# A new order of steps for one early-fusion kernel, and image 0's expert sums through the shared ring of PSUM banks

## The chip, the cores and the metric

The kernel runs on one core of one Trainium2 chip. The metric is the time of one execution in device microseconds (us); a kernel's time is the median of its runs. Engines are named PE (matmul), DVE (vector), ACT (scalar), POOL (GpSimd) and SP (which issues DMAs).

## The reference, cut to what matters

Two images of 256 tokens plus 32 text tokens (288 tokens, 192 features) go through a tokenizer and then two layers. Layer 0 is a second-order Taylor linear attention, then an expert chosen per image (one of three). Layer 1 is an attention with 12 heads that keeps only the largest scores of each row, then a mixture of eight experts, of which each token takes two.

```python
h = tok(x, ...)                                  # image tokens, then the text tokens behind them
h = h + taylor_attention(layernorm(h), ...)      # layer 0
h = h + one_expert_of_three(layernorm(h), ...)
h = h + top_k_attention(layernorm(h), ...)       # layer 1: scores below the row's threshold are dropped
z = gelu(einsum('bsh,ehd->bsed', x, down_w) + down_b)
expert_out = einsum('bsed,edh->bseh', z, up_w)
moe_out = einsum('bseh,bse->bsh', expert_out, sparse)
return layer_norm(x + moe_out, gamma, beta)
```

## The kernel before, in words

Everything is in SBUF in float32; tokens are tiled as 128, 128 and 32 rows, and both images are written out separately. The order of the work is a hand-over list, `PLAN`: 589 steps such as `scores0.0.1` or `tile.3.5.2`. Each engine's program walks the same list and issues only its own part of a step, so the list fixes the order on every engine, and the engines meet through semaphores. A step that an engine has to wait for holds up all that stands behind it on that engine.

The steps that matter here, with b the image and i = 3b + g one of six groups of four heads (nine score tiles of 128 rows):

- `qk.L.b.j`: one of six query/key products of layer L (PE, L917; DVE or ACT copies it out). `v.L.b`, `proj.L.b` (L928): values, output projection. On POOL the step `v.1.b` also prepares the spreads.
- `scores0`, `weigh0`, `values0`, `y_copy`, `y_norm`, `turn_att`: layer 0's attention in three groups of heads (PE L950, ACT L687, DVE L1353, PE L967, ACT L728, PE L977 and DVE, PE L894). `stats`, `norm`, `turn`: a layer norm and its transposes.
- `route0.b`, `gate0.b`, `up0.b.f` (L1000), `down0.b.c` (L1014), `add0.b`: the expert of layer 0, whose weights SP loads once `route0` knows which one it is.
- `part.i`: the scores of a group, copied out by DVE (L1456). `spread1.b`: their spreads. For each row of scores the kernel then looks for the threshold: three counting passes (`tile.i.1` to `tile.i.3`) in which ACT counts seven or nine tiles (L737) and DVE the rest; after a pass POOL narrows the bracket (`leave.i.k`, nine small instructions to L569) and DVE makes the next guess (`enter.i.k+1`, L1465 to L1471). `tile.i.4` marks what is near (DVE L1476, POOL or DVE subtract L602/L1490, DVE MAX8 L1498), `pick.i` takes the threshold, and `found.i`/`hits.i`, with a check on DVE at `enter.i.5`, confirm it.
- `tile.i.5.t` and `drain.i`: exponentials (ACT L708), mask (DVE L1531), transposes (PE L1060), copies (ACT L716), products with the values (PE L1079).
- `gate1`, `logits1`, `route1`: layer 1's router. `z.b.e` (PE L1111, ACT gelu L756) and `up1.b.e` (PE L1127) are the two products of expert e; `add1.b.e` (DVE L1587) adds its output, weighted, to a sum; `finish.b` is the last norm.

PSUM has eight banks. Five (0 to 4) are a ring: each result takes the next bank in the order of the list, and PE waits until the result five places earlier has been copied out (`bank`, L804). Banks 5 and 6 collect the attentions' values (`y_bank`). Image 0's expert sums of layer 1, and image 1's of layer 0, use fixed places (`token_out`, bank 7 and a part of bank 5):

```python
if b == 0:
    pe.wait_ge(*((sem("out1_added"), 2 * e) if e else (sem("down_added"), 2)))
for part in range(2):
    p = bank("up1", b, e, part) if b else token_out[part]
```

So in image 0 `up1.0.e` can start only when DVE has done `add1.0.e-1`. Image 1's sums (`up1.1.e`) already use the ring.

Of the kernel before, what the change touches and what calls it, by code (L numbers as in the profile page):

```python
# [116 lines left out]
tile.1.3.0-2 enter.2.1 tile.2.1.0-1 qk.1.1.3-5 enter.3.0 v.1.1 tile.2.1.2-8 leave.2.1 tile.1.3.3-7 part.3.0.4 part.3.4.4 part.3.8.1 enter.2.2  # L117
tile.2.2.0-2 tile.0.4.5-6 spread1.1 leave.3.0 tile.1.3.8 leave.1.3 tile.0.4.7 enter.4.0 part.4.0.4 part.4.4.4 tile.2.2.3-8 leave.2.2 enter.3.1
tile.3.1.0-4 tile.0.4.8 next8.0.7-8 pick.0 found.0 hits.0 enter.0.5 tile.0.5.0 enter.1.4 tile.1.4.0-1 tile.0.5.1-2 tile.1.4.2-3 tile.0.5.3-5
tile.1.4.4-5 tile.0.5.6-8 drain.0.9-11 leave.0.5 y_copy.1.0.0 enter.2.3 tile.1.4.6-8 next8.1.7-8 pick.1 found.1 hits.1 enter.1.5 tile.1.5.0  # L120
tile.2.3.0-5 part.4.8.1 leave.4.0 enter.5.0 part.5.0.4 part.5.4.4 part.5.8.1 leave.5.0 tile.3.1.5-8 leave.3.1 enter.4.1 tile.4.1.0-3 tile.1.5.1-2
tile.2.3.6-8 leave.2.3 tile.4.1.4-7 tile.1.5.3-8 drain.1.9 enter.2.4 tile.2.4.0-4 tile.4.1.8 leave.4.1 enter.5.1 tile.5.1.0-8 leave.5.1 drain.1.10-11
enter.3.2 tile.3.2.0 tile.2.4.5-6 y_norm.1.0.0 tile.2.4.7 leave.1.5 y_copy.1.0.1 y_norm.1.0.1 tile.3.2.1-8 tile.2.4.8 leave.3.2 enter.3.3 tile.3.3.0-8
leave.3.3 enter.4.2 tile.4.2.0-2 next8.2.7-8 pick.2 found.2 hits.2 enter.2.5 tile.2.5.0-2 enter.3.4 tile.3.4.0-2 tile.2.5.3-7 tile.3.4.3-4 tile.2.5.8
# [81 lines left out]
def fusion_program(nc, a, out):  # L206
# [3 lines left out]
    with ctx:  # L210
# [187 lines left out]
        def outputs_made(eng, n):  # L398

            b, e = divmod(n, E1)  # L400
            if b == 0:
                eng.wait_ge(sem("out1_ready"), 2 * (e + 1))
            else:
                filled(eng, "up1", b, e, 1)
# [1394 lines left out]
```

## Time and profile before

| | |
|---|---|
| runs of the kernel before | 404.26, 404.29 and 401.15 us; median 404.26 |
| the profiled execution | 400.94 us, span 399.0 us |
| busy in the span | PE 297.4 (75%), DVE 249.9 (63%), ACT 195.8 (49%), POOL 122.5 us (31%) |
| mean granted TensorE clock | 0.822 of full speed |

### The profile page before, as it was taken

What the parts mean: (1) busy time and instruction counts of PE and PEld (TensorE: products, weight loads), DVE (VectorE), ACT (ScalarE), POOL (GpSimd) and SP (SyncE); (2) the same over time, 40 slices, a digit from 0 to 9 for tenths busy, and PEclk for the clock granted to TensorE, in tenths of its full rate; (3) what the DMA queues carried; (4) which work ended last, traced back from release to release, by engine and by line L of the source; (5) the groups of instructions that cost most, each with busy time, mean ns of one, the idle gap of its engine ahead of it and who ended that gap; (6) DMA issues with size and microseconds to landing.
All of it is one profiled execution on the core that took longest, in us unless ns stands there. A gap on an engine that the chain in (4) does not pass through costs nothing.

```text
span 399.0 us, 6395 instructions
## 1 busy us (share of the span) xinstructions
PE 297.4 (75%) x1998; PEld 216.5 (54%) x1998; DVE 249.9 (63%) x863; ACT 195.8 (49%) x526; POOL 122.5 (31%) x292
## 2 busy tenths in 40 slices
...
GB/s 209 59 83 179 0 0 3 0 118 3 2 0 2 120 0 2 2 0 2 1 0 2 2 2 1 0 164 155 0 2 0 3 1 2 2 0 24 0 0 22
...
## 3 DMA queue, kind: packets, MB, share of 16 engines
...
## 4 chain that ended last, share of the span: by engine, by line
PE 46%; DVE 25%; ACT 10%; issue 9%; POOL 8%; DMA 1%; DVEq 1%; POOLq 0%; SPq 0%; ACTq 0%
PE banks L1127 6%; PE banks L1111 6%; ACT signs L737 5%; PE banks L917 5%; PE banks L928 4%; PE banks L1000 3%; DVE work L1476 3%; DVE below L1498 3%; DVE ps L1531 3%; PE banks L1040 2%; PE banks L950 2%; ACT sq L687 2%; PE banks L1014 2%; DVE score_store L1456 1%; PE banks L894 1%
## 5 line engine op out<-in xcount | busy, mean ns | idle before, releaser
L737 ACT ACTIVATE signs<-score_store,bracket 128x288 bf16<-128x288 f32 x138 | 71.7, 522 | 26.1 <-DVE bracket L1469 15.8
L593 POOL TENSOR_SCALAR var<-moments 128x3 f32<-128x3 f32 x10 | 3.0, 297 | 158.2 <-DVE moments L1289 158.1
L1060 PE MATMUL banks<-ident,ps 128*128 128x128 f32 x162 | 34.8, 362 | 18.6 <-DVE ps L1531 18.5
L602 POOL TENSOR_TENSOR work<-score_store,work 128x288 f32<-128x288 f32 x36 | 27.2, 762 | 44.4 <-DVE work L1476 44.0
L1060 PEld LDWEIGHTS banks<-ident,ps 128*128 128x128 f32 x162 | 23.8, 182 | 30.1 <-DVE ps L1531 26.6
L1127 PE MATMUL banks<-score_store,zT 128*128 128x192 f32 (+1 forms) x192 | 36.6, 335 | 2.4 <-DVE xhat L1587 2.4
L1531 DVE SCALAR_TENSOR_TENSOR ps<-score_store,thr,es 128x288 f32<-128x288 f32 x54 | 27.9, 539 | 16.1 <-ACT es L708 13.3
L716 ACT ACTIVATE psT<-banks 128x384 f32<-128x384 f32 x54 | 25.8, 487 | 20.1 <-PE banks L1060 19.9
L1127 PEld LDWEIGHTS banks<-score_store,zT 128*128 128x128 f32 (+1 forms) x192 | 26.2, 163 | 10.9 <-issue 8.6
L1111 PE MATMUL banks<-xT,score_store 128*128 128x288 f32 x128 | 32.0, 408 | 0.0
L917 PE MATMUL banks<-xT,w_qk 128*128 128x288 f32 x96 | 27.9, 451 | 1.7 <-DVE xT L1323 1.7
L1587 DVE SCALAR_TENSOR_TENSOR xhat<-banks,w,xhat 128x192 f32<-128x192 f32 (+1 forms) x48 | 17.0, 407 | 17.9 <-PE banks L1127 17.7
L1476 DVE TENSOR_SCALAR_CACHE_REDUCE work<-score_store,bracket 128x288 f32<-128x288 f32 x54 | 27.2, 510 | 1.5
L756 ACT ACTIVATE zT<-banks,b_z 128x288 f32<-128x288 f32 x32 | 16.0, 501 | 24.6 <-PE banks L1111 24.6
L1111 PEld LDWEIGHTS banks<-xT,score_store 128*128 128x128 f32 x128 | 24.1, 190 | 7.3 <-issue 0.9
L708 ACT ACTIVATE es<-score_store,nbias 128x288 f32<-128x288 f32 x54 | 27.8, 528 | 0.0
L1498 DVE MAX8 below<-work 128x8 f32<-128x288 f32 x54 | 24.2, 455 | 3.8 <-POOL work L602 3.7
L737 ACT ACTIVATION_READ_ACCUMULATOR signs<-score_store,bracket 128x1 f32 x138 | 25.9, 188 | 0.0
L917 PEld LDWEIGHTS banks<-xT,w_qk 128*128 128x128 f32 x96 | 20.0, 213 | 8.8 <-issue 3.1
L1456 DVE TENSOR_SCALAR_CACHE_REDUCE score_store<-banks 128x289 f32<-128x289 f32 x54 | 21.2, 453 | 3.7 <-PE banks L1040 2.1
L1040 PE MATMUL banks<-keys,queries 32*128 32x289 f32 x96 | 18.5, 597 | 3.3 <-DVE score_store L1456 2.0
L687 ACT ACTIVATE sq<-banks,ones_col 128x480 f32<-128x480 f32 x24 | 13.9, 661 | 10.3 <-PE banks L950 10.3
...
## 6 DMA issues: line engine op xcount, KB each, us to landing
...
```

Source lines behind the costliest of these rows:

```text
L602: pool.tensor_tensor(w, scores[:, i // NG, (i % NG) * GT + t, 0:T], w, ALU.subtract).then_inc(sem("pool_subs"), 1)
L708: act.activation(es[:, n % PR, :], scores[:, b, at, 0:T], ACT.Exp, scale=1.0 / TINY, bias=nbias[:, b, at:at + 1]).then_inc(sem("es_ready"), 1)
L716: out_of(act.activation(psT[:, n % PTR, :], p[:, 0:TP], ACT.Copy), "pt", i, t)
L737: act.activation(signs[:, n % 2, :], scores[:, b, at, 0:T], ACT.Sign, scale=-1.0, bias=bracket[:, b, 0, 0, at:at + 1], accum_out=bracket[: ...
L917: mm = pe.matmul(p[:, 0:T], w_qk[i][:, kc, j, :], xT[:, b, kc, 0:T], start=(kc == 0), stop=(kc == 1))
L1040: mm = pe.matmul(p[:, 0:T + 1], queries[r:r + 32, b, g, at:at + P], keys[r:r + 32, b, g, 0:T + 1], start=True, stop=True, tile_position=(r ...
L1060: mm = pe.transpose(p[:, kc * P:(kc + 1) * P], ps[:, n % PR, kc * P:(kc + 1) * P], ident[:])
L1111: mm = pe.matmul(p[:, 0:T], w_z[:, e, kc, f * P:(f + 1) * P], xT[:, b, kc, 0:T], start=(kc == 0), stop=(kc == 1))
L1127: mm = pe.matmul(p[0:m, at:at + D], zT[:, n % ZG, f, c * P:c * P + m], w_u[:, e, f, :], start=(f == 0), stop=(f == 1))
L1476: return dve.tensor_scalar(marks, tile_row(i, t), bracket[:, b, 0, 0, at:at + 1], -AIM, ALU.is_ge, ALU.add, accum_out=bracket[:, b, 0, 1, ...
L1498: step(dve.max(below[:, (i % NG) * GT + t, 0:8], work[:, n % WORK, :]))
L1531: dve.scalar_tensor_tensor(ps[:, n % PR, 0:T], tile_row(i, t), thr[:, i // NG, at:at + 1], es[:, n % PR, :], ALU.is_ge, ALU.mult).then_inc ...
```

## The change

`PLAN` is replaced by a list with the same 589 steps in another order. In the code, `token_out` becomes `down_out` (bank 6 and a part of bank 5) and serves only image 1's layer-0 expert; image 0's `up1` takes two places of the ring for each expert, as image 1's does, and `add1` gives them back. A wait on `down_added` goes to PE's first use of bank 6 for the values of layer 1. Sixteen more results pass through the ring (331 places where there were 315).

```diff
-RING = 5
+RING_BANKS = (0, 1, 2, 3, 4)
+RING = len(RING_BANKS)
...
-        elif (name, args[0]) == ("up1", 1):
+        elif name == "up1":
             keys += [(name, *args, part) for part in range(2)]
...
-        token_out = [banks[:, 7, 0:2 * D], banks[0:TXT, 5, 0:D]]
+        down_out = [banks[:, 6, 0:2 * D], banks[0:TXT, 5, 0:D]]
...
                     for part in range(2):
                         emptied(pe, "v", 1, b, part)
+                    if b == 0:
+                        pe.wait_ge(sem("down_added"), 2)
...
-                if b == 0:
-
-                    pe.wait_ge(*((sem("out1_added"), 2 * e) if e else (sem("down_added"), 2)))
                 for part in range(2):
-                    p = bank("up1", b, e, part) if b else token_out[part]
+                    p = bank("up1", b, e, part)
...
-                    if b:
-                        full(mm, "up1", b, e, part)
-                    else:
-                        mm.then_inc(sem("out1_ready"), 1)
+                    full(mm, "up1", b, e, part)
...
-                    if b:
-                        out_of(ins, "up1", b, e, part)
-                    else:
-                        ins.then_inc(sem("out1_added"), 1)
+                    out_of(ins, "up1", b, e, part)
...
-image stats.0.0 norm.0.0 stats.0.1 turn.0.0 norm.0.1 qk.0.0.0-5 scores0.0.0 v.0.0 scores0.0.1 weigh0.0.0 turn.0.1 values0.0.0 y_copy.0.0.0 weigh0.0.1
-scores0.0.2 weigh0.0.2 qk.0.1.0 y_norm.0.0.0 values0.0.1 y_copy.0.0.1 values0.0.2 y_norm.0.0.1 y_copy.0.0.2 y_norm.0.0.2 turn_att.0.0 proj.0.0
-stats.1.0 qk.0.1.1-5 norm.1.0 token_sum.1.0 turn.1.0 route0.0 v.0.1 gate0.0 scores0.1.0-1 weigh0.1.0 values0.1.0 y_copy.0.1.0 weigh0.1.1 scores0.1.2
-weigh0.1.2 y_norm.0.1.0 up0.0.0-5 down0.0.0-2 add0.0 stats.2.0 norm.2.0 values0.1.1 y_copy.0.1.1 values0.1.2 y_norm.0.1.1 y_copy.0.1.2 y_norm.0.1.2
-turn.2.0 turn_att.0.1 proj.0.1 stats.1.1 norm.1.1 qk.1.0.0-5 enter.0.0 token_sum.1.1 route0.1 turn.1.1 part.0.0.4 spread1.0 part.0.4.4 part.0.8.1
-v.1.0 leave.0.0 enter.1.0 part.1.0.4 part.1.4.4 part.1.8.1 leave.1.0 enter.0.1 tile.0.1.0-6 up0.1.0-5 down0.1.0-2 tile.0.1.7-8 leave.0.1 enter.0.2
-tile.0.2.0-2 enter.1.1 tile.0.2.3-8 leave.0.2 tile.1.1.0-8 leave.1.1 enter.0.3 tile.0.3.0-8 leave.0.3 enter.2.0 part.2.0.4 gate0.1 add0.1 stats.2.1
-enter.1.2 tile.1.2.0-3 part.2.4.4 part.2.8.1 leave.2.0 tile.1.2.4-8 leave.1.2 norm.2.1 turn.2.1 qk.1.1.0-2 enter.0.4 tile.0.4.0-4 enter.1.3
...
-y_copy.1.1.0 y_norm.1.1.0 up1.0.1 tile.5.3.0-8 leave.5.3 tile.4.5.2 add1.0.1 tile.4.5.3 up1.0.2 add1.0.2 tile.4.5.4-8 drain.4.9-11 leave.4.5
-y_copy.1.1.1 enter.5.4 tile.5.4.0-7 up1.0.3 add1.0.3 z.0.4-7 tile.5.4.8 next8.5.7-8 pick.5 found.5 up1.0.4 hits.5 enter.5.5 tile.5.5.0-8 drain.5.9-11
-leave.5.5 add1.0.4 y_norm.1.1.1 y_copy.1.1.2 y_norm.1.1.2 turn_att.1.1 proj.1.1 stats.3.1 up1.0.5 add1.0.5 up1.0.6 norm.3.1 turn.3.1 gate1.1 add1.0.6
-up1.0.7 add1.0.7 finish.0 z.1.0-3 logits1.1 route1.1 up1.1.0 add1.1.0 up1.1.1 add1.1.1 up1.1.2 add1.1.2 up1.1.3 add1.1.3 z.1.4-7 up1.1.4 add1.1.4
...
+image stats.0.0 norm.0.0 stats.0.1 turn.0.0 norm.0.1 qk.0.0.0-5 scores0.0.0 v.0.0 weigh0.0.0 turn.0.1 scores0.0.1 weigh0.0.1 values0.0.0 qk.0.1.0
+y_copy.0.0.0 y_norm.0.0.0 scores0.0.2 weigh0.0.2 values0.0.1 qk.0.1.1-2 y_copy.0.0.1 y_norm.0.0.1 values0.0.2 y_copy.0.0.2 qk.0.1.3-4 y_norm.0.0.2
+turn_att.0.0 qk.0.1.5 proj.0.0 stats.1.0 norm.1.0 scores0.1.0 v.0.1 turn.1.0 token_sum.1.0 route0.0 scores0.1.1 weigh0.1.0 values0.1.0 y_copy.0.1.0
+scores0.1.2 y_norm.0.1.0 up0.0.0-5 weigh0.1.1-2 values0.1.1 y_copy.0.1.1 values0.1.2 y_norm.0.1.1 down0.0.0 gate0.0 y_copy.0.1.2 y_norm.0.1.2
+down0.0.1-2 add0.0 stats.2.0 turn_att.0.1 norm.2.0 proj.0.1 turn.2.0 stats.1.1 norm.1.1 qk.1.0.0-5 token_sum.1.1 turn.1.1 route0.1 enter.0.0 v.1.0
+part.0.0.4 spread1.0 part.0.4.4 part.0.8.1 leave.0.0 enter.1.0 part.1.0.4 part.1.4.4 part.1.8.1 leave.1.0 enter.2.0 enter.0.1 tile.0.1.0-6 up0.1.0-5
+tile.0.1.7-8 leave.0.1 enter.0.2 tile.0.2.0-8 leave.0.2 gate0.1 part.2.0.4 enter.1.1 tile.1.1.0-8 leave.1.1 enter.0.3 down0.1.0-2 add0.1 stats.2.1
+part.2.4.4 tile.0.3.0-8 leave.0.3 enter.1.2 tile.1.2.0-3 norm.2.1 part.2.8.1 enter.0.4 tile.1.2.4 turn.2.1 leave.2.0 tile.0.4.0-2 enter.2.1
+tile.1.2.5-8 leave.1.2 tile.2.1.0 tile.0.4.3-4 qk.1.1.0-5 tile.0.4.5 enter.1.3 tile.2.1.1 v.1.1 tile.0.4.6 tile.0.4.7 tile.2.1.2-4 tile.2.1.5-8
...
+enter.2.4 tile.2.4.0 tile.1.5.6 tile.1.5.7-8 drain.1.9-10 enter.3.2 tile.3.2.0-7 drain.1.11 tile.2.4.1-7 y_norm.1.0.0 tile.2.4.8 next8.2.7 leave.1.5
+y_copy.1.0.1 y_norm.1.0.1 tile.3.2.8 enter.5.1 tile.5.1.0-6 leave.3.2 enter.3.3 tile.3.3.0-8 leave.3.3 next8.2.8 pick.2 found.2 enter.4.2 tile.5.1.7-8
...
+add1.0.0 up1.0.1 add1.0.1 up1.0.2 tile.4.5.3-4 enter.5.4 tile.5.4.0 add1.0.2 up1.0.3 tile.4.5.5-6 tile.5.4.1-2 add1.0.3 tile.4.5.7-8 drain.4.9-11
+leave.4.5 y_copy.1.1.1 z.0.4-6 tile.5.4.3-8 next8.5.7-8 pick.5 found.5 hits.5 enter.5.5 tile.5.5.0 z.0.7 up1.0.4 add1.0.4 tile.5.5.1-4 tile.5.5.5-8
+y_norm.1.1.1 drain.5.9-11 leave.5.5 y_copy.1.1.2 y_norm.1.1.2 up1.0.5 add1.0.5 turn_att.1.1 proj.1.1 stats.3.1 norm.3.1 up1.0.6 add1.0.6 up1.0.7
+add1.0.7 turn.3.1 finish.0 gate1.1 z.1.0-3 logits1.1 route1.1 up1.1.0 add1.1.0 up1.1.1 add1.1.1 up1.1.2 add1.1.2 up1.1.3 add1.1.3 z.1.4-7 up1.1.4
...
```

## Rows read from the trace of the kernel before

**Rows 1.** Windows by stage: length; PE, PEld, DVE, ACT, POOL busy; PEclk; DMA share, GB/s.

```profile
45.00:128.00 83.00, 70.23 (x562) 52.91 (x562) 41.33 (x121) 28.35 (x56) 9.15 (x16) 0.93 0.06 15
128.00:169.00 41.00, 32.54 (x160) 23.21 (x160) 21.35 (x100) 25.39 (x89) 13.14 (x52) 0.79 0.10 30
169.00:252.00 83.00, 47.51 (x319) 33.29 (x318) 66.98 (x252) 57.24 (x185) 43.12 (x122) 0.62 0.00 1
252.00:340.00 88.00, 67.48 (x575) 48.93 (x574) 66.19 (x225) 60.67 (x154) 26.56 (x58) 0.86 0.14 37
```

**Rows 2.** The same view, cut where the granted clock changes.

```profile
181.80:284.20 102.40, 56.74 (x420) 39.65 (x423) 78.41 (x290) 72.69 (x231) 43.98 (x127) 0.58 0.12 32
284.20:391.00 106.80, 94.70 (x671) 70.14 (x664) 66.63 (x233) 51.45 (x109) 19.36 (x38) 1.00 0.01 3
```

**Rows 3.** Timeline of PE in layer 0.

```profile
71.24 2.31 PE L928 MATMUL banks<-w_o,attT 96*128 96x192 f32 x12 [0.69 <-ACT attT L667]
73.47 5.12 PE L917 MATMUL banks<-xT,w_qk 128*128 128x288 f32 x20
...
94.11 6.06 PE L1000 MATMUL banks<-xT,score_store 128*128 128x288 f32 x24 [0.34 <-ACT sq L687]
...
118.62 6.09 PE L917 MATMUL banks<-xT,w_qk 128*128 128x288 f32 x24
```

**Rows 4.** Timeline of ACT: first tile of group 0's first and second count.

```profile
137.79 0.53 ACT L737 ACTIVATE signs<-score_store,bracket 128x288 bf16<-128x288 f32 x1 [9.26 <-POOL bracket L537]
...
148.70 0.52 ACT L737 ACTIVATE signs<-score_store,bracket 128x288 bf16<-128x288 f32 x1
```

**Rows 5.** Timeline of DVE: group 0's third and fourth guess.

```profile
156.26 0.21 DVE L1465 RECIPROCAL diff<-diff 128x9 f32<-128x9 f32 x1 [7.64 <-POOL diff L569]
...
167.61 0.55 DVE L1323 COPY xT<-banks 96x384 f32<-96x384 f32 x1 [1.61 <-PE banks L894]
168.09 0.20 DVE L1465 RECIPROCAL diff<-diff 128x9 f32<-128x9 f32 x1
```

**Rows 6.** Timeline of PE: products of `qk.1.1`, transposes and values of group 0.

```profile
168.43 7.59 PE L917 MATMUL banks<-xT,w_qk 128*128 128x288 f32 x24 [0.85 <-DVE xT L1323]
...
204.15 2.51 PE L1060 MATMUL banks<-ident,ps 128*128 128x128 f32 x9 [1.62 <-DVE ps L1531]
206.59 1.51 PE L1079 MATMUL banks<-psT,vals 128*32 128x128 f32 x24
```

**Rows 7.** Timeline of DVE before group 2's probabilities.

```profile
244.78 0.21 DVE L1465 RECIPROCAL diff<-diff 128x9 f32<-128x9 f32 x1 [2.29 <-POOL diff L569]
...
251.18 1.43 DVE L1531 SCALAR_TENSOR_TENSOR ps<-score_store,thr,es 128x288 f32<-128x288 f32 x3 [2.15 <-ACT es L708]
```

**Rows 8.** Timeline of all engines around the probabilities of group 5.

```profile
329.09 2.33 PE L1127 MATMUL banks<-score_store,zT 128*128 128x192 f32 x12
...
329.47 1.28 ACT L708 ACT_TABLE_LOAD   x1
...
330.77 1.39 ACT L708 ACTIVATE es<-score_store,nbias 128x288 f32<-128x288 f32 x3
331.34 1.38 DVE L1531 SCALAR_TENSOR_TENSOR ps<-score_store,thr,es 128x288 f32<-128x288 f32 x3 [1.95 <-ACT es L708]
...
334.82 0.55 PE L1060 MATMUL banks<-ident,ps 128*128 128x128 f32 x3 [0.25 <-DVE ps L1531]
...
337.45 0.52 DVE L1531 SCALAR_TENSOR_TENSOR ps<-score_store,thr,es 128x288 f32<-128x288 f32 x1 [0.28 <-ACT es L708]
...
337.88 1.05 DVE L1587 SCALAR_TENSOR_TENSOR xhat<-banks,w,xhat 128x192 f32<-128x192 f32 x3
```

**Rows 9.** Timeline of PE in the tail.

```profile
342.25 0.83 PE L894 MATMUL banks<-ident,att 128*96 128x128 f32 x6 [1.12 <-DVE att L1381]
...
356.14 8.03 PE L1111 MATMUL banks<-xT,score_store 128*128 128x288 f32 x32
```

**Rows 10.** Groups by line (page): the experts' second products.

```profile
L1127 PE MATMUL banks<-score_store,zT 128*128 128x192 f32 (+1 forms) x192 | 36.6, 335 | 2.4 <-DVE xhat L1587 2.4
```

More of the change, by code:

```diff
@@ L117 @@
[L117 to L124, printed above, removed]
@@ L125 @@
-drain.2.9 tile.3.4.5-8 next8.3.7 tile.4.2.3-7 drain.2.10-11 leave.2.5 y_copy.1.0.2 y_norm.1.0.2 tile.4.2.8 leave.4.2 enter.5.2 tile.5.2.0-1 enter.4.3
-tile.4.3.0-3 next8.3.8 pick.3 found.3 hits.3 enter.3.5 tile.3.5.0 turn_att.1.0 proj.1.0 stats.3.0 tile.5.2.2-6 tile.4.3.4-5 tile.3.5.1-2 tile.4.3.6-8
-tile.3.5.3-6 leave.4.3 enter.4.4 tile.3.5.7-8 drain.3.9 tile.4.4.0 norm.3.0 tile.5.2.7-8 leave.5.2 drain.3.10 tile.4.4.1-2 turn.3.0 gate1.0 z.0.0-3
-enter.5.3 tile.4.4.3-8 next8.4.7-8 pick.4 found.4 hits.4 drain.3.11 leave.3.5 enter.4.5 tile.4.5.0 logits1.0 route1.0 up1.0.0 add1.0.0 tile.4.5.1
@@ new lines @@
+part.2.4.4 tile.0.3.0-8 leave.0.3 enter.1.2 tile.1.2.0-3 norm.2.1 part.2.8.1 enter.0.4 tile.1.2.4 turn.2.1 leave.2.0 tile.0.4.0-2 enter.2.1
+tile.1.2.5-8 leave.1.2 tile.2.1.0 tile.0.4.3-4 qk.1.1.0-5 tile.0.4.5 enter.1.3 tile.2.1.1 v.1.1 tile.0.4.6 tile.0.4.7 tile.2.1.2-4 tile.2.1.5-8
+leave.2.1 tile.1.3.0-7 tile.0.4.8 enter.3.0 part.3.0.4 spread1.1 enter.2.2 tile.2.2.0 next8.0.7-8 pick.0 part.3.4.4 part.3.8.1 found.0 hits.0
+tile.1.3.8 leave.1.3 enter.0.5 tile.0.5.0 leave.3.0 enter.4.0 part.4.0.4 tile.0.5.1 tile.2.2.1-8 leave.2.2 tile.0.5.2-3 enter.1.4 tile.1.4.0-1
@@ new lines @@
+tile.0.5.4 tile.0.5.5-6 tile.1.4.2 enter.3.1 tile.1.4.3 tile.0.5.7-8 tile.3.1.0 enter.2.3 tile.1.4.4-8 tile.3.1.1-3 drain.0.9-11 leave.0.5
+y_copy.1.0.0 part.4.4.4 part.4.8.1 leave.4.0 next8.1.7-8 pick.1 found.1 hits.1 enter.1.5 tile.1.5.0 tile.2.3.0 enter.5.0 part.5.0.4 tile.1.5.1
+tile.3.1.4-8 leave.3.1 tile.2.3.1-6 tile.2.3.7-8 leave.2.3 part.5.4.4 part.5.8.1 leave.5.0 tile.1.5.2 enter.4.1 tile.4.1.0-8 leave.4.1 tile.1.5.3-5
+enter.2.4 tile.2.4.0 tile.1.5.6 tile.1.5.7-8 drain.1.9-10 enter.3.2 tile.3.2.0-7 drain.1.11 tile.2.4.1-7 y_norm.1.0.0 tile.2.4.8 next8.2.7 leave.1.5
@@ new lines @@
+y_copy.1.0.1 y_norm.1.0.1 tile.3.2.8 enter.5.1 tile.5.1.0-6 leave.3.2 enter.3.3 tile.3.3.0-8 leave.3.3 next8.2.8 pick.2 found.2 enter.4.2 tile.5.1.7-8
+leave.5.1 hits.2 enter.2.5 tile.2.5.0-2 enter.3.4 tile.2.5.3-4 tile.3.4.0-1 tile.2.5.5-6 tile.4.2.0-1 tile.3.4.2-3 tile.2.5.7-8 drain.2.9 tile.3.4.4-8
+tile.4.2.2-4 drain.2.10-11 leave.2.5 y_copy.1.0.2 y_norm.1.0.2 tile.4.2.5-6 tile.4.2.7-8 leave.4.2 enter.5.2 tile.5.2.0-8 leave.5.2 next8.3.7-8 pick.3
+found.3 hits.3 turn_att.1.0 enter.4.3 tile.4.3.0 enter.3.5 tile.3.5.0 tile.4.3.1-3 proj.1.0 stats.3.0 tile.3.5.1 tile.4.3.4-8 leave.4.3 tile.3.5.2
```

32 lines of the change are left out of this document (11 added, 21 removed).

## The prediction, made before the change was run

> **What bounds the kernel now.** I read four views in this order. The windows by stage come first [rows 1]: no engine is full anywhere between 45 and 340 us. In layer 0 (45 to 128) PE is busy 70.2 of 83.0 us and DVE half the time, so this stage is PE with holes of 12.8 us. In the first counting passes (128 to 169) nothing is over 80%: this is a chain of hops between ACT, POOL and DVE. From 169 to 340 DVE leads with 67.0 of 83 and 66.2 of 88 us, so 16.0 and 21.8 us of DVE holes are all that an order of steps can win there. Second comes the granted clock [rows 2]: PE is at 1.2 GHz for most of 181.8 to 284.2 us (0.58 on average) and at 2.4 GHz from 284.2 to 391.0. Third, the timeline, for the holes themselves: what ended each and what stood behind it [rows 3 to 8]. Last, the tail after the last attention [rows 9]: image 1's experts, PE at full clock without holes. That part, some 43 us from 356.1 to the end at 399.0, has the same order in both lists, and I move it as a block.
>
> So the question is how much earlier `z.1.0`, at 356.14 us before, can start. The new list has the same work on each engine (two table loads apart, below), hence I followed both lists step by step and asked at each checkpoint which wait now ends last. Where PE's price depends on the clock, I took the price at the clock of the same stretch before.
>
> **Layer 0.** Before, `qk.0.1.1-5` (5.12 us of PE) stands behind `proj.0.0` and PE is through with both at 78.6 us [rows 3]. The new list puts the five into the attention of image 0. Three waits stay there: `scores0.0.1` now waits until ACT has copied `turn.0.1` out of the ring (about 1.0 us), `scores0.0.2` until DVE, behind a mask, has copied `qk.0.1.0` (0.3), and `turn_att.0.0` for its norm (0.9). By my sum `proj.0.0` ends at 77.1 with all six products done, which is 1.5 us better. Then `scores0.1.0` and `v.0.1` fill the wait for the layer norm, which the products filled before, so that image 1's squares are made while PE turns the norm. `up0.0.0` follows at 90.0 where it was at 94.1 [rows 3]: another 2.6. The move brings `route0.0` about 3 us later than before and with it SP's weight loads; they now land just ahead of `up0.0.0`, so this load is late next. If it came 2 us later, 2 us of the lead would go. From there both lists do the same PE work to the end of `qk.1.0`; I get 120.3 for 124.7 [rows 3]. Lead: 1.5 + 2.6 + 0.3 = **4.4 us** of the 12.8 that PE had free.
>
> **First counting passes.** `v.1.0` (2.9 us on PE) now stands ahead of `part.0`, and not between `part.0` and `part.1`. ACT's first count starts at about 134.6 for 137.8, its second (behind image 1's gelus) at 143.0 for 148.7 [rows 4]: a lead of 5.7. DVE's largest hole, 7.64 us before the third guess of group 0 [rows 5], shrinks to 4 us, since `gate0.1` and `part.2.0.4` stand ahead of that guess; `add0.1`, `stats.2.1` and `part.2.4.4` follow in the gap before its count. DVE's fourth guess therefore has only `norm.2.1` and one tile ahead of it, and the 1.61 us wait for `turn.2.1` comes behind it. I get 160.0 for 168.1 [rows 5]: lead **8 us**. What is queued behind the new waits: `tile.0.3.7-8` and so POOL's `leave.0.3` behind `add0.1`, which waits for PE's `down0.1` (8 us of products from 144 on). POOL is free 4 us earlier than before even so.
>
> **From there to group 2.** All six `qk.1.1` products now come before DVE's `tile.0.4.5` and `enter.1.3`. At half clock, 7.59 us as before [rows 6], PE ends them at 168.3 and DVE waits 1.3 us for them: a new wait, which full clock would save. Against it, two waits of DVE should go: 2.29 us for POOL before group 3's guess and most of the 2.15 us for the exponentials of group 2 [rows 7]; counts of groups 1 to 5 and copies of scores fill DVE where it waited for brackets. By the walk DVE does 30 us of work between the first mask of group 1 and that of group 2 nearly without a hole, and the first mask of group 2 falls at 238 for 251.2 [rows 7]: lead **13 us**. This is the term that I trust least.
>
> **Groups 3 to 5.** Here the walk gains one more microsecond: the first mask of group 5 at 317.3 for 331.3 [rows 8]. Then part is given back. The list puts `z.0.7`, `up1.0.4` and `add1.0.4` between the first and the second mask of group 5. ACT had one table load there, 1.28 us, between gelu and exponential [rows 8]; now it goes exponential, gelu, exponential, which is two loads more, 2.6 us. After them the pipeline takes 6.1 us from the second to the last mask as before, and I get 326.9 for 337.97: lead **11 us**. At most 0.7 of `add1.0.4`'s 1.05 us, which before stood after the last mask [rows 8], adds to this.
>
> On these loads the trace shows 1.28 us and the exponential 0.02 us behind the load's end [rows 8]. The Trainium skill, page "ScalarE: Activation LUTs", section "What ACT_TABLE_LOAD costs", gives 1283 ns for the load and some 1380 ns more for a drain, 2.66 us for a switch; by it the two would cost 5.3 us and the lead would be 8. The trace bears out the first part and shows no drain there.
>
> **The ring.** Before, PE waits 2.4 us in all for earlier sums in 192 instructions [rows 10], which bounds what the ring can win by itself. Its cost: five transposes of groups 4 and 5 now take banks that `add1.0.0` to `add1.0.4` must give back first. In the walk DVE is through with four of these in time; the fifth is in the 11 us above. Unhidden, each costs DVE's 1.05 us to PE's 2.33 us [rows 8], so the edit lies between -2.4 and +5 to +12 us. I take 0, near the lower end, because the adds stand just ahead of the masks that need them. The new wait on `down_added` is met 30 us early.
>
> **The tail.** `up1.0.5` (2.3 us) stands ahead of `turn_att.1.1`, which was ready at 342.25 [rows 9]: 1.3 us lost. `up1.0.6-7` are done while DVE and POOL make the last norm, so that `up1.0.7` no longer stands between `gate1.1` and `z.1.0`: 1.9 us won. `z.1.0` starts at 344.6 for 356.14 [rows 9].
>
> **The sum.** 4.4 + 3.6 + 5 + 1 - 3 + 0.6 = 11.6 us. A walk of this kind leaves out the hops between some 200 steps, and every error makes it longer; I take off 3 us, an estimate at 0.015 us a step, and forecast a lead of 8.5 us. The profiled execution took 400.94 us (span 399.0), so the sum gives 392.4; the median of the runs lies 3.3 us higher, which gives 395.8. I predict 394.5 us.
>
> **The rivals.** *PE becomes the bound of the probabilities.* The list is tight where PE needs DVE and ACT within a tile. At half clock a tile costs PE 2.51/3 = 0.84 us of transposes, at full clock 0.55 [rows 6, 8], and half a group's values 1.51 us; nine tiles and two such halves are 10.5 us of PE, at full clock some 7. If the masks of groups 0 to 3 have to wait for PE, each group costs 3.5 to 4 us. Two groups use up the lead; with all four (14 to 16 us) the kernel is at 410 to 412 us, slower than before. For it: PEclk 0.58 [rows 2] and nothing in the list that raises it. Against: DVE and ACT, not PE, had the larger share of that stretch (78.4 and 72.7 of 102.4 us, PE 56.7). The Trainium skill, "TensorE: Matmul & The Clock Gate", section "What's actually happening", says that the slow clock is the default and that activity releases it; the rows agree. Chance 0.11.
>
> *The lead is used up by DVE's waits.* The 5 us between the fourth guess and group 2 rest on DVE without holes. If its share stays at the 78% of [rows 1], that term goes, and with the ring's +5 and a late weight load of 2 us the kernel is at 400.5 to 405: no difference. Chance 0.17.
>
> *PE's clock rises.* If the denser list brings the middle to 2.4 GHz, the wait for `qk.1.1` goes and 1 to 1.5 us in each of four groups: 7 us more, 387 us. Chance 0.08.
>
> *The ring overlaps nothing.* `add1.0.e` still follows `up1.0.e` closely on DVE, so the sums would run as before; the time is that of the list alone, within 2.4 us of the forecast. It is inside the range, and I count it there. My forecast has 0.64.
>
> **How the numbers follow.** Range: the full walk on the lower base, 389, less a risen clock for part of it, gives 388; the upper end takes in the lost DVE term and the ring's cost, 404. Faster by over 1% (below 400.2 us; 1% is about what a measurement of this kernel tells from no change): 0.64 + 0.08 = 0.72. Within 1%: 0.17. Slower: 0.11.
>
> **What would show it.** `qk.1.0` over near 121 us; the second count of group 0 starting near 143; its fourth guess at 160 to 162; the first mask of group 2 before 242; 14 table loads for 12, two of them around `z.0.7`; `z.1.0` at 345 to 348, and the 43 us behind it unchanged. I am wrong if the transposes' idle time is put down to ACT's copies and DVE's masks to PE in groups 0 to 3, if DVE's idle time between 160 and 240 stays at 20%, or if the first gelus wait for weights.

## The result, and the profile after

The changed kernel takes **382.98 us** (median of 380.0, 382.56, 383.4 and 386.13) against 404.27 for the kernel before: a ratio of 0.9498, interval 0.9433 to 0.9562. The prediction was 394.5 (388 to 404): right in direction, below its range in time. The profiled execution took 380.0 us, span 378.2, at a mean granted clock of 0.826. Ratios leave out executions in a second, slower state, in which the records show a lower granted clock; medians are of all runs. The kernel before ran beside every experiment, and its median moved from 401.1 to 407.3 us from one set of runs to another, so a difference of a few us between medians counts here only where a trace shows it.

The windows by stage of the changed kernel, against [rows 1], with three further windows for the clock:

```profile
45.00:124.00 79.00, 69.63 (x570) 53.52 (x570) 41.38 (x123) 28.77 (x56) 9.94 (x16) 0.93 0.06 16
124.00:155.00 31.00, 26.53 (x150) 18.84 (x150) 19.43 (x93) 22.29 (x78) 11.13 (x44) 0.94 0.13 39
155.00:232.00 77.00, 47.94 (x320) 32.37 (x318) 66.35 (x255) 57.70 (x189) 41.86 (x115) 0.66 0.01 1
232.00:320.00 88.00, 69.70 (x551) 51.66 (x555) 67.49 (x229) 64.86 (x164) 30.70 (x73) 0.80 0.15 37
...
119.00:126.40 7.40, 7.40 (x57) 5.76 (x55) 5.75 (x24) 2.16 (x4) 3.88 (x6) 1.00 0.04 4
126.40:136.60 10.20, 10.20 (x56) 7.60 (x56) 7.28 (x39) 5.48 (x17) 2.76 (x12) 1.00 0.37 114
...
156.00:267.00 111.00, 69.64 (x485) 47.84 (x486) 91.72 (x335) 83.98 (x269) 59.09 (x161) 0.64 0.12 30
```

Layer 0 is 4 us shorter, the first counting passes 10, and the third window 6 (83 to 77): DVE does the same 66 us of work there with 10.7 us of holes for 16.0. The timeline gives the steps; its rows answer to [rows 3 to 9]:

```profile
74.35 2.23 PE L926 MATMUL banks<-w_o,attT 96*128 96x192 f32 x12
...
91.05 6.06 PE L998 MATMUL banks<-xT,score_store 128*128 128x288 f32 x24 [0.36 <-ACT sq L685]
...
114.43 6.06 PE L915 MATMUL banks<-xT,w_qk 128*128 128x288 f32 x24 [0.85 <-DVE xT L1317]
...
131.09 0.54 ACT L735 ACTIVATE signs<-score_store,bracket 128x288 bf16<-128x288 f32 x1 [6.72 <-POOL bracket L535]
...
139.29 0.52 ACT L735 ACTIVATE signs<-score_store,bracket 128x288 bf16<-128x288 f32 x1
...
155.19 0.21 DVE L1459 RECIPROCAL diff<-diff 128x9 f32<-128x9 f32 x1 [0.96 <-POOL diff L567]
...
153.91 1.51 PE L892 MATMUL banks<-ident,xhat 128*96 128x128 f32 x6 [4.47 <-DVE xhat L1311]
...
156.76 8.35 PE L915 MATMUL banks<-xT,w_qk 128*128 128x288 f32 x24 [1.34 <-DVE xT L1317]
...
163.21 0.52 DVE L1331 TENSOR_SCALAR keys<-banks,b_qk 128x288 f32<-128x288 f32 x1 [2.39 <-PE banks L915]
...
232.21 1.38 DVE L1525 SCALAR_TENSOR_TENSOR ps<-score_store,thr,es 128x288 f32<-128x288 f32 x3 [0.96 <-ACT es L706]
...
282.90 6.76 PE L1124 MATMUL banks<-score_store,zT 128*128 128x192 f32 x36
...
306.61 0.54 ACT L706 ACTIVATE es<-score_store,nbias 128x288 f32<-128x288 f32 x1
...
307.16 1.28 ACT L754 ACT_TABLE_LOAD   x1
307.17 0.52 DVE L1525 SCALAR_TENSOR_TENSOR ps<-score_store,thr,es 128x288 f32<-128x288 f32 x1 [2.10 <-ACT es L706]
...
309.36 1.28 ACT L706 ACT_TABLE_LOAD   x1
310.66 0.96 ACT L706 ACTIVATE es<-score_store,nbias 128x288 f32<-128x288 f32 x2
311.22 0.95 DVE L1525 SCALAR_TENSOR_TENSOR ps<-score_store,thr,es 128x288 f32<-128x288 f32 x2 [1.70 <-ACT es L706]
...
323.54 0.86 PE L892 MATMUL banks<-ident,att 128*96 128x128 f32 x6
...
327.33 4.60 PE L1124 MATMUL banks<-score_store,zT 128*128 128x192 f32 x24
...
335.46 7.92 PE L1111 MATMUL banks<-xT,score_store 128*128 128x288 f32 x32
```

`proj.0.0` ends at 76.6, `up0.0.0` starts at 91.05 and waits for no weights, `qk.1.0` ends at 120.5: layer 0 as walked. The counts of group 0 start at 131.1 and 139.3 and the fourth guess at 155.2: 3.5 to 4.8 us earlier than walked. DVE meets the new wait for `qk.1.1` (2.39 us; the walk had 1.3). `z.1.0` starts at 335.46, 20.7 us ahead of before, and the 42.7 us behind it are as they were. Between the first and the second mask of group 5 the two added table loads stand as foreseen; the exponential follows the load after 0.02 us.

The page's group of the experts' second products, against [rows 10]:

```profile
L1124 PE MATMUL banks<-score_store,zT 128*128 128x192 f32 (+1 forms) x192 | 36.3, 334 | 0.5 <-DVE xhat L1581 0.5
```

PE's waits for earlier sums went from 2.4 to 0.5 us. That looks like 2 us; the experiments show that it is more.

In the sum of the prediction, stretch by stretch (us; run 8, below, has the same steps up to `z.0.7`):

| stretch | before | walk | changed kernel | run 8 |
|---|---|---|---|---|
| start to end of `qk.1.0` | 124.7 | 120.3 | 120.5 | 119.4 |
| to the fourth guess of group 0 | 43.4 | 39.7 | 34.7 | 38.4 |
| to the first mask of group 2 | 83.1 | 78.0 | 77.0 | 77.5 |
| to the first mask of group 5 | 80.2 | 79.3 | 75.0 | 76.6 |
| to the end of its last mask | 6.6 | 9.6 | 10.3 | 7.2 |
| to `z.1.0` | 18.2 | 17.7 | 18.0 | 16.6 |

So the walk was 9.1 us too long, 5.0 of it in the first counting passes and 4.3 between groups 2 and 5; and nothing measured stands for the 3 us taken off for hops.

### The profile page after: what moved, and what is told of

The parts are those of the page before. It is cut to its first block and busy times, and to the rows that moved or that the text cites. A ratio compares the mean times of both kernels' runs of the same rounds, so it can differ in the third digit from the quotient of the medians.

```text
span 378.2 us, 6402 instructions
## 1 busy us (share of the span) xinstructions
PE 293.9 (78%) x1998; PEld 214.8 (57%) x1998; DVE 248.9 (66%) x863; ACT 197.8 (52%) x528; POOL 123.5 (33%) x292
## 5 line engine op out<-in xcount | busy, mean ns | idle before, releaser
L1058 PE MATMUL banks<-ident,ps 128*128 128x128 f32 x162 | 37.4, 382 | 17.9 <-DVE ps L1525 17.8
L1058 PEld LDWEIGHTS banks<-ident,ps 128*128 128x128 f32 x162 | 26.1, 195 | 30.5 <-DVE ps L1525 26.7
L714 ACT ACTIVATE psT<-banks 128x384 f32<-128x384 f32 x54 | 25.8, 484 | 21.3 <-PE banks L1058 21.1
L915 PE MATMUL banks<-xT,w_qk 128*128 128x288 f32 x96 | 28.9, 459 | 3.0 <-DVE xT L1317 3.0
L1450 DVE TENSOR_SCALAR_CACHE_REDUCE score_store<-banks 128x289 f32<-128x289 f32 x54 | 21.3, 453 | 1.3 <-PE banks L1038 1.3
L1038 PE MATMUL banks<-keys,queries 32*128 32x289 f32 x96 | 17.6, 557 | 3.3 <-DVE score_store L1450 1.7
L685 ACT ACTIVATE sq<-banks,ones_col 128x480 f32<-128x480 f32 x24 | 13.9, 661 | 10.2 <-PE banks L948 10.2
```

What stands on the lines that cost most here:

```text
L714: out_of(act.activation(psT[:, n % PTR, :], p[:, 0:TP], ACT.Copy), "pt", i, t)
L915: mm = pe.matmul(p[:, 0:T], w_qk[i][:, kc, j, :], xT[:, b, kc, 0:T], start=(kc == 0), stop=(kc == 1))
L1058: mm = pe.transpose(p[:, kc * P:(kc + 1) * P], ps[:, n % PR, kc * P:(kc + 1) * P], ident[:])
L1450: out_of(dve.tensor_scalar(scores[:, b, at, 0:T + 1], p[:, 0:T + 1], 1.0, None, ALU.mult, ALU.max, accum_out=smax[:, b, at:at + 1]), "s1", ...
```

## The experiments

### Which part of the new list wins what

Runs 3 to 6 take the new order only as far as one step and then before's order, with before's code (sums in fixed places); run 7 is the other half. Run n is the one whose label begins with e and n. The lines where the lists join (+ stands for the new order):

```diff
@@ run 3 @@
+down0.0.1-2 add0.0 stats.2.0 turn_att.0.1 norm.2.0 proj.0.1 turn.2.0 stats.1.1 norm.1.1 qk.1.0.0-5
 enter.0.0 token_sum.1.1 route0.1 turn.1.1 part.0.0.4 spread1.0 part.0.4.4 part.0.8.1 v.1.0
@@ run 4 @@
+v.1.0 part.0.0.4 spread1.0 part.0.4.4 part.0.8.1 leave.0.0 enter.1.0 part.1.0.4 part.1.4.4 part.1.8.1
 leave.1.0 enter.0.1 tile.0.1.0-6 up0.1.0-5 down0.1.0-2
@@ run 5 @@
+norm.2.1 part.2.8.1 enter.0.4 tile.1.2.4 turn.2.1 leave.2.0
 tile.1.2.5-8 leave.1.2 qk.1.1.0-2 tile.0.4.0-4
@@ run 6 @@
+next8.2.8 pick.2 found.2 enter.4.2 tile.5.1.7-8 leave.5.1 hits.2
 tile.4.2.0-2 enter.2.5 tile.2.5.0-2 enter.3.4 tile.3.4.0-2
@@ run 7 @@
 v.1.0 leave.0.0 enter.1.0 part.1.0.4 part.1.4.4 part.1.8.1
+leave.1.0 enter.2.0 enter.0.1 tile.0.1.0-6 up0.1.0-5 tile.0.1.7-8
```

> The new order up to the end of qk.1.0 alone (the first 82 steps are the same set in both lists), then the order of before; the code of before. My forecast's term: PE through with qk.1.0 4.2 us earlier, and all of it kept, 0.988 to 0.991 of before. Theory of the clock (the further lead in the first counting passes comes from PE staying at 2.4 GHz where it fell to 1.2 GHz at 127 us, and that hangs on v.1.0 standing ahead of part.0): still a fall of the clock near 123 us here, and no more than 4 to 5 us in all. Rival (the denser layer 0 is what keeps the clock): no fall before the counts, 7 to 9 us, 0.978 to 0.983.

> The new order up to part.1.8.1 alone (the first 96 steps, again the same set), so v.1.0 stands ahead of part.0 and tiles 0 to 6 of the first count behind part.1; then the order of before, with its code. Theory of the clock: PE at 2.4 GHz through the copies of the first scores, the first count 6 to 7 us earlier and 8 to 9 us in all, 0.977 to 0.981 of before. Rival (the lead of the passes is worth nothing without the new order behind them, since DVE then waits elsewhere): 0.985 to 0.99, as without the moved v.1.0.

> New order up to the fourth guess of group 0 (enter.0.4), the order of before from there on, sums in their fixed places. The changed kernel leads by 12.9 us at that step. If each stretch of the new order keeps what it wins (theory), this kernel takes 404.3 - 12 = 392 us (390 to 394.5), as much as the whole list with fixed sums (392.5). If the old order behind it runs into waits of its own, as it did when only the first 82 steps were new (lead 2.5 us, time 0.0), the time is 397 to 401 us (rival).

> New order up to the counts of group 2 (hits.2), the order of before for what follows, sums in their fixed places. The changed kernel leads by 17.8 us at the first mask of group 3. Theory: 404.3 - 17 = 387 us (385 to 390), so less than the whole new list with fixed sums (392.5), whose loss lies in group 4, where products wait for sums. Rival: the fixed places cost the same with either order behind them, or the lead is used up in groups 3 to 5: 391 us or more.

> The complement of the fourth run: before's order to part.1.8.1, the new order and the ring from there. The changed kernel had a lead of 9.4 us at this step, of 20.7 at z.1.0. Theory (leads add): 383 + 9 = 392 us (390 to 394). Rival (the early lead is mostly waiting room that the later order doesn't need): 383 to 388 us.

Measured: 402.02, 394.62, 395.46, 388.76 and 393.71 us. Layer 0 alone brings at most 2.3 us (ratio 1.000, interval 0.9952 to 1.0047); in its profile the lead of 2.5 us at the end of `qk.1.0`, short of the 4.2 expected and to be kept, is lost in the two stretches in which PE's clock falls and did not before (299.5 to 306.4 and 343.9 to 350.7 us). With the order to `part.1.8.1` it is 9.7 us against a median of 404.3 (its ratio lies between the two expectations), and the complement, run 7, has 10.6: together 20.3 of the 21.3. The theory of run 7 gave 390 to 394 and held, and its rival (383 to 388) fell. How well the leads add is less sure: by the ratios, run 4 has 0.9838 (0.9679 to 0.9997) and run 7 0.9843 (0.9767 to 0.9919), together 3.2% of the 5.0%.

Run 5 lies between the two expectations and shows nothing beyond run 4: from the fourth guess to the first mask of group 2 it needs 86.1 us, where before needs 83.1 and the changed kernel 77.0, so the new order to the fourth guess pays only with what follows it. Run 6 held too (388.8, expected 385 to 390): with fixed sums, *half* the list is faster than the whole (392.5, run 1 below). In their profiles that difference does not lie between the masks of groups 2 and 5, where its expectation put it (81.0 and 81.6 us, next section): run 1 has a fall of the clock in the first passes that run 6 has not (38.3 for 34.7 us to the fourth guess) and the two table loads (9.9 for 6.6 us in group 5's masks).

### The ring and the order of groups 3 to 5

Run 1 is the new list with before's code, run 2 before's list with the ring (`add1.0.4` behind `tile.5.5.0`, as the ring needs it), run 16 the list of run 6 with the ring, and run 11 the changed kernel with a sixth bank.

```diff
@@ run 1: before's code, the new PLAN; runs 2 and 16: the changed code, and @@
-up1.0.4 hits.5 enter.5.5 tile.5.5.0-8 drain.5.9-11 leave.5.5 add1.0.4
+up1.0.4 hits.5 enter.5.5 tile.5.5.0 add1.0.4 tile.5.5.1-8 drain.5.9-11 leave.5.5
@@ run 11 @@
-RING_BANKS = (0, 1, 2, 3, 4)
+RING_BANKS = (0, 1, 2, 3, 4, 7)
```

> The new list with the code of before: image 0's expert sums stay in their fixed places, so up1.0.e waits for add1.0.e-1. Theory (the list alone makes the gain, the ring at most the 2.4 us that PE waited for sums): 0.950 to 0.956 of before, some 382 to 386 us. Rival (the ring is what lets the list work, because up1.0.5 to up1.0.7 now overlap with the norm): the lead at z.1.0 falls by two additions of 1.05 us and their hops for each of three experts, 4 us or more, and the kernel is at 0.96 or above.

> The list of before with image 0's sums in the ring; add1.0.4 is moved from behind the last mask of group 5 to just behind the first, since the ring's places would otherwise never come free. Theory (the ring by itself brings nothing): 0.995 to 1.005 of before. Rival (PE's waits for sums were on the path): 0.99 or less. If the transposes have to wait for banks: above 1.005.

> The sixth run (new order to hits.2, then before's order) with the ring, and add1.0.4 one place earlier, behind tile.5.5.0, as the ring needs it. It completes a square: behind the same first half, groups 3 to 5 in the old order with fixed sums took 388.8 us, in the new order with fixed sums 392.5 and in the new order with the ring 383.0. Theory (the ring wins nothing by itself; it lets products stand close to one another, which only the new order of groups 3 to 5 does): 388 to 390.5 us, as with before's list, where it took 405.2 for 404.3. Rival (the ring wins by itself once the front half is faster): 383.5 to 386 us.

> The changed kernel with bank 7, which it leaves unused, as a sixth bank of the ring. If waits for banks still cost something (PE shows 0.5 us idle before the image 0 products in groups 4 and 5, and 1.7 us before scores in 172 to 268), 0.5 to 2 us less: 381 to 382.5. Rival: five banks are enough, and the time is 383 within 0.5 us; the ring's worth is that a product need not wait for the sum just before it, and one bank more adds nothing to that.

Measured: 392.51 (run 1), 405.18 (run 2), 391.68 (run 16) and 381.78 us (run 11). The theory of run 1 fell and its rival held; runs 2 (ratio 1.0103, 0.9929 to 1.0277) and 16 lie somewhat above what was expected of a ring that wins nothing by itself, and their rivals fell. From the first mask of group 2 to that of group 5, between the masks' ends:

| | old order | new order |
|---|---|---|
| fixed places | 80.1 (before), 81.0 (run 6) | 81.6 (run 1) |
| ring | 81.4 (run 2), 82.7 (run 16) | 75.0 (changed), 75.4 (run 11) |

Neither the ring nor the order wins anything here without the other; together they win 5 to 6 us. Run 7, with before's front half, takes 75.0 as well. The timeline of run 1 shows why, PE and DVE in group 4, and PE behind the last mask:

```profile
285.64 2.23 PE L1127 MATMUL banks<-score_store,zT 128*128 128x192 f32 x12
...
289.92 1.06 DVE L1587 SCALAR_TENSOR_TENSOR xhat<-banks,w,xhat 128x192 f32<-128x192 f32 x3
...
291.12 4.32 PE L1127 MATMUL banks<-score_store,zT 128*128 128x192 f32 x12 [3.25 <-DVE xhat L1587]
...
294.13 0.74 DVE L1587 SCALAR_TENSOR_TENSOR xhat<-banks,w,xhat 128x192 f32<-128x192 f32 x2 [3.15 <-PE banks L1127]
...
296.03 4.21 PE L1127 MATMUL banks<-score_store,zT 128*128 128x192 f32 x12 [0.59 <-DVE xhat L1587]
...
340.32 3.69 PE L1127 MATMUL banks<-score_store,zT 128*128 128x192 f32 x12 [3.06 <-DVE xhat L1587]
```

`up1.0.1` waits 3.25 us for `add1.0.0`, which stands on DVE behind the router's softmax; then DVE waits 3.15 us for PE, because the products run at 1.2 GHz after PE's hole (4.32 us for 2.23; the granted clock is 0.5 from 289.8 to 300.0 us). In the changed kernel the same three products run in one piece, 282.90 to 289.66.

The same happens once more behind the last mask, outside the stretch of the table: `up1.0.7` waits 3.06 us for `add1.0.6`, which stands on DVE behind the norm, and takes 3.69 us, where the changed kernel has `up1.0.6` and `up1.0.7` in one piece (327.33). From the last mask to `z.1.0` run 1 needs 20.4 us for 18.0. So behind the new order the ring wins 6.6 and 2.4 us, 9.0 us in these two profiles; the medians differ by 9.5. In all, PE's waits for sums in image 0 are 6.9 us in run 1. In the old order, which has other steps between one product and the next, they are 2.4 us. Run 11 says that five banks are enough: the sixth moved nothing in that stretch, and its median lies 1.2 us below the changed kernel's, too little to count.

### The two table loads

Run 8 puts `z.0.7` behind `z.0.6`, so that its gelu lies with the others.

```diff
-leave.4.5 y_copy.1.1.1 z.0.4-6 tile.5.4.3-8 next8.5.7-8 pick.5 found.5 hits.5 enter.5.5 tile.5.5.0 z.0.7 up1.0.4 add1.0.4
+leave.4.5 y_copy.1.1.1 z.0.4-7 tile.5.4.3-8 next8.5.7-8 pick.5 found.5 hits.5 enter.5.5 tile.5.5.0 up1.0.4 add1.0.4
```

> The changed kernel with z.0.7 directly behind z.0.6: its gelu then lies beside the other three and the two further table loads of 1.28 us go. If the loads stand on the path, as the prediction has it, 2.6 to 3.3 us less than the changed kernel: 379.7 to 380.4 us, and the lead between the first and the last mask of group 5 is not given back. Rival: in that place ACT is not what ends last, and the time stays within 1 us of 383.

Measured: 381.77 us, 1.2 less, where 2.6 to 3.3 less were expected. In its timeline ACT and DVE stand so:

```profile
310.05 1.28 ACT L705 ACT_TABLE_LOAD   x1
311.34 1.39 ACT L705 ACTIVATE es<-score_store,nbias 128x288 f32<-128x288 f32 x3
...
311.91 0.52 DVE L1524 SCALAR_TENSOR_TENSOR ps<-score_store,thr,es 128x288 f32<-128x288 f32 x1 [2.12 <-ACT es L705]
```

The loads are gone, and from the first to the last mask it takes 7.2 us for 10.3. But the first mask now waits for all four gelus, and from the first mask of group 2 to that of group 5 it takes 76.6 us for 75.0. Over both stretches 1.5 us are won. (The 1.4 us that run 8 wins behind them go with the clock, which fell from 311.6 to 318.4 us in the changed kernel and not in run 8.) Run 13, with run 8's order and the sixth bank, took 381.85 us, no less than run 11; over the same two stretches it wins 0.7 us on run 11, and run 14 (below) 1.1 on run 12. The loads are on the path; moving them wins 0.7 to 1.5 of their 2.6 us and no time that these medians can tell.

> z.0.7 behind z.0.6 together with six banks. By their runs alone -1.2 us each: 380.6 us if they add; 381.5 to 382 if both show the same chance of the clock.

### PE's clock

Runs 9, 10, 12 and 14 add products that nobody reads, into bank 7, which the changed kernel leaves free:

```diff
+            def idle_products(n):
+                for _ in range(n):
+                    pe.matmul(banks[:, 7, 0:P], ident[:], ident[:], start=True, stop=True)
...
                 elif name == "turn":
+                    if args == [2, 1]:
+                        idle_products(20)
                     pe.wait_ge(sem("xhat_ready", *args), 3)
@@ run 10, in turn_probs (and 8 in sum_hits) @@
+                if i < 4:
+                    idle_products(3)
                 pe.wait_ge(sem("ps_ready"), n + 1)
@@ runs 12 and 14, in proj (and 5 ahead of qk.1.0 and qk.1.1) @@
+                if (i, b) == (0, 1):
+                    idle_products(8)
```

> The changed kernel with 25 further 128x128 products into the unused bank 7 (results read by nobody): 20 ahead of PE's 4.47 us wait for turn.2.1, at 149.4 us, 5 ahead of qk.1.1. Theory (the clock is what the walk mis-priced in the first passes): PE's clock doesn't fall at 151 us, the six qk.1.1 take 6.0 us for 8.35, enter.1.3 comes 2 to 2.5 us earlier, and 380.5 to 381.5 us result. Rival: DVE has other work to make up, or the fall only comes a few us later: within 1 us of 383.

> As the run before, and besides 3 such products ahead of every wait for masked probabilities and 8 ahead of every wait for hits in groups 0 to 3 (143 products more, about 26 us of PE at 2.4 GHz). The clock should stay high in most of 172 to 267 us. Theory A (of the rival 'PE's clock rises'): 1 to 1.5 us less in each of four groups, 376 to 379 us. Theory B (DVE sets the pace there, with 4.3 us of waits for exponentials and 1.3 us for PE between 172 and 268): no more than 1.5 us below the run before. Theory C: the products delay the transposes behind them by 0.55 us a tile, 2 to 6 us slower.

Measured: 382.8 (run 9) and 385.09 us (run 10, which adds 140 products to run 9's 25, not 143). Run 9 won nothing in the median: in its profile the fall at 151 us is gone, and with it DVE's wait for `qk.1.1`, but one at 128.0 to 138.2 is there that the changed kernel's profile hasn't. Run 8's profile had by chance shown what the first fall of the clock costs. The changed kernel's order is the same up to there, and its window above has 1.00 and 56 matmuls in 126.4 to 136.6; run 8's windows (PE busy without a hole before and in it):

```profile
119.00:126.40 7.40, 7.40 (x61) 5.98 (x59) 5.61 (x24) 2.16 (x4) 2.84 (x4) 1.00 0.14 38
126.40:136.60 10.20, 10.20 (x36) 6.61 (x36) 6.62 (x33) 3.77 (x15) 1.92 (x8) 0.50 0.30 90
```

At 1.2 GHz PE gets through 36 matmuls for 56, the scores of group 0 come later, and the way from `qk.1.0` to the fourth guess is 38.4 us for 34.7. The other profiles of this order say the same: 38.3 us in runs 1, 5, 9 and 16 with a fall of 10 us, 36.5 in run 11 with one of 7, and 34.3 to 34.7 in runs 6, 10 and 13 without one. Before had this fall as well (127.2 to 137.4). The Trainium skill, page "TensorE: Matmul & The Clock Gate", section "What's actually happening", says of the start of a kernel that the point at which the clock changes varies from run to run. These two executions differ in more than that: with the same steps up to there, PE's clock falls in the middle of its work in one and stays up in the other.

Run 10 asks the same of the middle. Its windows, and below them DVE's group of masks between 157 and 268 us (for the changed kernel between 156 and 267 that group has 6.9 us of idle time, 4.3 of it for exponentials):

```profile
124.00:157.00 33.00, 32.70 (x206) 24.87 (x205) 20.85 (x102) 24.28 (x83) 12.49 (x48) 1.00 0.13 37
157.00:268.00 111.00, 88.14 (x748) 74.90 (x749) 92.00 (x334) 85.15 (x269) 58.18 (x161) 0.85 0.11 30
```

```profile
L1538 DVE SCALAR_TENSOR_TENSOR ps<-score_store,thr,es 128x288 f32<-128x288 f32 x36 | 19.3, 566 | 8.6 <-ACT es L706 6.1 <-PE banks L1045 1.3 <-issue 1.1
```

PE's clock is 0.85 instead of 0.64, and in windows of the same length DVE gets through the same 92 us of work. So the higher clock brought no time, as theory B had it. Run 10 can't tell this from a small gain that the products themselves took back (theory C): the masks' waits for exponentials rose from 4.3 to 6.1 us, and its median is 2.3 us above that of run 9, within theory C's 2 to 6. The 3.7 us above, and the stretch around 151 us, are where the clock was seen to cost time.

> The changed kernel with 38 idle products into bank 7 in PE's holes: 8 ahead of proj.0.1 (hole of 1.5 us), 5 ahead of qk.1.0 and of qk.1.1, 20 ahead of turn.2.1. In five profiles of the same order so far, PE's clock fell near 127 us in three (from the end of qk.1.0 to the fourth guess of group 0: 37.3 to 39.2 us) and stayed up in two (35.5 us). Theory: the holes before 113 us help to bring the fall about; with them filled the stretch takes 35.5 us and the median falls by 2 to 3 us, to 380 to 381. Rival: the fall follows from the small products behind qk.1.0 (1 to 8 columns), the filling changes nothing there, and the median stays at 382 to 384.

> z.0.7 behind z.0.6 together with the idle products of fill_early. If the two table loads are worth 2.5 us where the clock is the same, and the clock's fall at 127 us 2 to 3, then 377.5 to 379 us; if the filling does nothing, 381.5 as with z.0.7 alone.

Measured: **378.21 us** (run 12; ratio to before 0.9382, 0.932 to 0.9443), more than the 2 to 3 us expected, and 378.67 (run 14; 0.9357, 0.9287 to 0.9426), as expected. Run 12 in the place where the changed kernel waits 4.47 us with its clock falling at 151.2 us:

```profile
148.34 4.63 PE L815 MATMUL banks<-ident 128*128 128x128 f32 x40
152.97 0.86 PE L897 MATMUL banks<-ident,xhat 128*96 128x128 f32 x6
153.67 1.28 PE L815 MATMUL banks<-ident 128*128 128x128 f32 x10
155.82 6.06 PE L922 MATMUL banks<-xT,w_qk 128*128 128x288 f32 x24 [0.87 <-DVE xT L1328]
```

The six `qk.1.1` take 6.06 us for 8.35. Run 12's profile has no fall between 89 and 167 us; run 14's has a shorter one (128.5 to 135.3). Of eleven profiles of this order to there without the early products, six have a fall that begins between 125.9 and 128.4, five have none (in two of these it comes at 110.5). So the filling doesn't rule the fall out.

The fall at 151 us is worth less than the 2 to 2.5 us expected: from the fourth guess to the first mask of group 2 it takes 75.9 to 76.4 us in runs 9, 10, 12 and 14, in which the products keep the clock up there, and 77.0 to 77.5 in the changed kernel and runs 1, 8, 11 and 13. The profiles of run 12 and of the changed kernel, both without the first fall, differ by 2.9 us: 1.0 up to the end of `qk.1.0`, 1.1 in this stretch and 1.1 behind the last mask, less 0.3 between. How the 3 to 5 us of the medians (run 12 against the changed kernel, run 14 against run 8) divide between the two falls isn't settled.

The mean granted clock of all runs of 12 and 14 is 0.818 to 0.847, for 0.805 to 0.826 of the changed kernel. Run 12 is faster than before; its median is also 4.8 us below that of the changed kernel, though the two intervals against before just touch (up to 0.9443, from 0.9433).

Run 15 puts `v.1.0` back behind `part.0.8.1`, where before had it.

```diff
-down0.0.1-2 add0.0 stats.2.0 turn_att.0.1 norm.2.0 proj.0.1 turn.2.0 stats.1.1 norm.1.1 qk.1.0.0-5 token_sum.1.1 turn.1.1 route0.1 enter.0.0 v.1.0
-part.0.0.4 spread1.0 part.0.4.4 part.0.8.1 leave.0.0
+part.0.0.4 spread1.0 part.0.4.4 part.0.8.1 v.1.0 leave.0.0
```

> The changed kernel with v.1.0 (2.33 us of PE) behind part.0.8.1, where the list of before had it. Theory (the new place lets key statistics and scores go without waiting, as the walk has it): DVE's first scores come up to 2 us earlier but its bracket later; from the end of qk.1.0 to the fourth guess 1 to 2 us longer at the same clock, 384 to 385 us. Rival: ACT's gelus and DVE's copies set this stretch and the place of v.1.0 is worth less than 0.5 us: 383.

Measured: 384.2 us. With a fall at 123.6 to 133.9 it needs 39.4 us from the end of `qk.1.0` to the fourth guess, where runs 8 and 9 with the fall need 38.4 and 38.3: one microsecond for the move, at the low edge of what was expected, though the fall also comes earlier here (3.4 us behind `qk.1.0` for 7.0 in run 8).

## Why the prediction was wrong

Direction and most places were right; the lead was 20.7 us at `z.1.0` where I had 11.6, less 3. By its number the forecast fits the new list without the ring (run 1: 392.5 us), but that is partly luck, since the price of the clock and the allowance for hops are in it too.

**Right.** Layer 0: 120.3 walked, 120.5 measured, 119.1 to 122.2 in the other runs with this layer 0 (124.6 in run 4, whose clock fell from 110.6 to 120.8). The stretch from the fourth guess to the first mask of group 2, the term that I trusted least: 78 us walked, 77.0 measured (75.9 in run 12). The tail. The two loads, without a drain. The rival that PE becomes the bound of the probabilities fell: in 172 to 268 us DVE's masks wait 4.3 us for exponentials and 1.3 for scores. The rival of the risen clock put most of its 7 us on the middle, where run 10 won nothing; its first part, the wait for `qk.1.1`, does go where the clock stays up (runs 9, 10, 12 and 14) and is worth 0.6 to 1.6 us. The rival that the ring overlaps nothing, with the time that of the list alone within 2.4 us, fell: the list alone is 9.5 us slower.

**The step that failed first** is "Where PE's price depends on the clock, I took the price at the clock of the same stretch before". That stretch of before had the fall at 127.2 us, and I carried it over as a property of the stretch. At that clock the walk was good: 39.7 us against 38.4 in run 8. The profiled execution had no fall and took 34.7, so 3.7 of the 5.0 us are the clock. It is also partly chance: of eleven profiles of this order six have the fall. The medians of before and of the changed kernel both lie some 3 us above their profiles (3.3 and 3.0), and what the clock did in the executions without a profile isn't on record, so how much of the 21.3 us between the medians this step explains stays open.

**The step that failed for good** is the ring: "PE waits 2.4 us in all for earlier sums in 192 instructions, which bounds what the ring can win by itself ... I take 0". By itself it is even right (runs 2 and 16: nothing). But a wait in the trace of before is measured behind before's order. The new order puts the products of image 0 close together; with fixed places three of them wait for the sum before them (3.25, 0.59 and 3.06 us in run 1, and then products at half the clock), with the ring they run in one piece. The walk had 79.3 us for groups 2 to 5, near what the kernels have that make at most one of the two changes (80 to 83), and the pair takes 75.0. That is 4.3 us: the term "one more microsecond" of groups 3 to 5 was 5.2. Which of the walk's waits in this stretch was too long isn't on record. Behind the new order the ring is worth 9.0 us in all (run 1 against the changed kernel), for a bound of 2.4; the 2.4 us of it behind the last mask the walk had, without putting them down to the ring.

**The hop allowance** of 3 us had no row behind it, and no run shows it. "Every error makes it longer" is not so: a walk that serializes a little too much, as in the first passes (1.3 us at the same clock), errs to the other side. Without it the forecast would have been 391.5.

**The loads** were sized right where they stand (3.1 us between the masks of group 5, by run 8) but not as a loss against another order: a gelu that goes first delays the first mask, and 0.7 to 1.5 us of 2.6 remain.

**Two readings** are off without weight in the forecast. From 252 to 340 us PE (67.5 us), not DVE (66.2), is the busiest engine of [rows 1]. And the second rival's terms (5 + 5 + 2 us on 394.5) make up to 406.5, not 400.5 to 405.

Against the profile the terms add up: 3.7 (clock) + 1.3 + 1.0 (walk at the same clock) + 4.3 (ring and order together) - 1.2 (layer 0, group 5 and the tail) make 9.1; with the 3 us of the allowance 12.1 of the 12.4 us between 392.4 and the profiled 380.0.
